# A two-layer GNN block on one core: layer 1's end moved into layer 1, block by block, and layer 2 in the same program in 14 chunks of 448 nodes

### Which function is being tuned?

```python
N, E = 6250, 206250                     # nodes; edges with self loops, sorted by dst
def gnn0(x, W1, b1, W2, b2):            # layers 1 and 2 of the text
    dis = rsqrt(max(deg, 1)); norm = dis[src] * dis[dst]
    h = relu(segment_sum((x @ W1)[src] * norm[:, None], dst) + b1)
    h = relu(segment_sum((h @ W2)[src] * norm[:, None], dst) + b2)
    return (x + h) * 0.5                # here too each node has one more edge, to itself
def gnn1(x):                            # the MLP
    agg = segment_sum(edge_attr_64, dst)          # 206250 x 64 -> 6250 x 64
    h = leaky_relu(concat([x, agg, u[0]]) @ w1 + c1)   # 256 wide
    h = leaky_relu(h @ w2 + c2)
    return h @ w3 + c3
h = relu(layernorm(x)); x = x + gnn0(h, ...)
h = relu(layernorm(x)); x = x + gnn1(h, ...)
```

### Which lines change?

All that follows the attribute phase becomes one program, written out without loops for the case of one round; the general case moves whole into the other arm of a branch.

- In the attribute phase `turn_nodes`, `keep` and their 13 stores go. ACT stores h node-major to `h_d` in 4 DMAs.
- The own edge becomes part of each block's product: 8 matmuls against an identity (`own`), 6 of 128 columns and 2 of 64, in the same PSUM sum. So a block is copied out by ACT (`take_block`) and DVE's `add_block` goes.
- Layer 1's end runs per block, two blocks behind the building: PE multiplies three or four node columns by W1 (`first_linear`) after group 2, DVE scales them and adds the bias before group 4 (`add_bias`), ACT applies relu and rounds after group 5 (`high`), DVE takes the low half before group 1 of the next block (`low`). The two halves lie over `total`, in place.
- The matrix is stored by SP, and only blocks 0 to 11. Blocks 12 and 13 stay in SBUF, and layer 2 starts with them (`TURN`).
- Layer 2 has 14 chunks of 448 nodes, 4 node columns of 112. `linear` now gives node-major rows, so the turning behind it and the loads of `h1T_d` and of the scales go. The output is relu(...)/2 added to x + h/2, which POOL prepares (`add_half`).

The core of the diff, in this order: ACT's stores of h, PE's turnings, the orders of blocks, SP's stores and loads, DVE's block, ACT's block, PE's product with the own edge, PE's block, and layer 2's chunks on PE.

```diff
-                    if i >= 1:
-                        keep(i - 1)
+                    if i % 4 == 0:
+                        c = max(k - 3 * TB, 0)
+                        act.wait_ge(s_h, i + 1)
+                        act.dma_start(h_d[c * P:(k + n) * P, :].rearrange("(c p) f -> p c f", p=P), h[:, c:k + n, :]
+                                      ).then_inc(s_h_d, 16)
...
-                    if 15 <= m < 15 + len(BATCH):
-                        turn_nodes(m - 15)
...
+        TURN = [NB - 2, NB - 1] + list(range(NB - 2))
+        DONE = [BN * b // P for b in range(NB + 1)]
...
+                    for b in range(NB - 2):
+                        sp.wait_ge(evicted, (b + 1) * WINDOWS)
+                        sp.dma_start(adj_d[:, :, b * BN:(b + 1) * BN], adj[:, b % 2, :, :]).then_inc(saved[b % 2], 16)
...
+                    for e in range(2, NB):
+                        sp.wait_ge(dense2_done, e - 1)
+                        sp.wait_ge(saved[TURN[e] % 2], 16 * (TURN[e] // 2 + 1))
+                        sp.dma_start(adj[:, e % 2, :, :], adj_d[:, :, TURN[e] * BN:(TURN[e] + 1) * BN]
+                                     ).then_inc(adj_ready[e % 2], 16)
+                        small_loads(e)
...
+                    for b in range(NB):
+                        for j in range(BG):
+                            if b == 1 and j == 1:
+                                vectors()
+                            if b >= 2 and j == 4:
+                                add_bias(b - 2)
+                            if b >= 3 and j == 1:
+                                low(b - 3)
+                            dve.wait_ge(codes_ready, b + 1)
...
+                            if b >= 2 and j == 1:
+                                take_block(b - 2)
+                            if b >= 2 and j == 5:
+                                high(b - 2)
...
+                def multiply(half, b, c, g, done):
+                    if c == HI - 1:
+                        own(half, b, g)
+                    for s in range(2):
+                        ins = nc.tensor.matmul(dense_p[:, half, 0:BN], g[:, c, s, :], adj[:, half, c, :],
+                                               start=(c == 0 and s == 0), stop=(c == HI - 1 and s == 1))
+                    if c == HI - 1:
+                        ins.then_inc(done, 1)
...
+                            if b >= 2 and j == 2:
+                                pe.wait_ge(taken, b - 1)
+                                first_linear(b - 2)
...
+                    for e in range(NB):
+                        if e >= 2:
+                            pe.wait_ge(adj_ready[e % 2], 16 * (e // 2))
+                            pe.wait_ge(tot_ready, e - 1)
+                        between = stages(e - 1, None) if e else []
+                        for c in range(HI):
+                            if e == 0 and c in DONE[:NB]:
+                                pe.wait_ge(lo_ready, DONE.index(c) + 1)
...
+                            multiply(e % 2, TURN[e], c, g2, dense2_done)
```

More of the change, by code:

```diff
@@ L13 @@
+import itertools
 from contextlib import ExitStack
@@ L820, in load_rounds @@
             return eng.value_load(rounds_i[0:1, 0:1], min_val=1, max_val=ROUNDS)
[L822 to L843, removed]
-                turned = sem(f"turned{layer}", ph)
-                codes_ready = sem(f"codes_ready{layer}", ph)
-                hot_ready = sem(f"hot_ready{layer}", ph)
-                built = sem(f"built{layer}", ph)
-                evicted = sem(f"evicted{layer}", ph)
-                saved = sem(f"saved{layer}", ph)
-                dense_done = sem(f"dense_done{layer}", ph)
-                taken = sem(f"taken{layer}", ph)
-                zeroed = sem(f"zeroed{layer}", ph)
-                block = ph.enter_context(nc.Block())
-                def either(eng, build):
-                    rounds = load_rounds(eng)
@@ new lines, in build @@
+        with ExitStack() as first:
+            code = sb("code", [P, 2, 2, BP, 2], F16, first)
+            st = sb("st", [P, 2, GU, UP, P], F16, first)
+        z1 = sb("z1", [P, M1, BN], F32)
+        a1 = sb("a1", [P, M1, BN], F32)
+        z2 = sb("z2", [P, M2, BN], F32)
+        a2 = sb("a2", [P, M2, BN], F32)
+        hT = sb("hT2", [P, BN], F32)
+        yT = sb("yT", [P, BN], F32)
+        hl = sb("hl", [P, GN4, F], F32)
+        xt = sb("xt", [P, 2, GN4, F], F32)
+        late = adj_all[:, 2 * HI * BN:2 * HI * BN + 2 * GU * UP * MV].bitcast(F32)
@@ L868, in _, with gpsimd @@
[L868 to L869 removed]
+                        self.s_start = sem("s_start_r2", ph)
+                        self.indices = sem("indices_r2", ph)
+                        self.relative = sem("relative_r2", ph)
+                        self.fetched = [sem(f"fetched_r2_{h}", ph) for h in range(2)]
+                def gpsimd(self, pool, rounds):
                     def fetch(r, i, h):
[L873 to L874 removed]
+                        gate(pool, self.turned, r * NB + i * 2 + (h + 1))
+                        fetch_codes(pool, start_1, start_i1, ql_1, self.indices, self.fetched, r, i, h)
@@ L958, in _ @@
-                    either(dve, build)
-                @block.scalar
-                def _(act):
+                        ).then_inc(self.taken, 1)
+                    dve.sem_inc(self.taken, 2)
+                    with dve.Fori(0, rounds) as r:
+                        with dve.Fori(0, 2) as b:
+                            with dve.Fori(0, BG) as j:
+                                group(r, b, j)
+                        with dve.Fori(2, NB) as b:
+                            with dve.Fori(0, 2) as j:
+                                group(r, b, j)
+                            add_block(r, b - 2)
+                            with dve.Fori(2, BG) as j:
+                                group(r, b, j)
+                        add_block(r, NB - 2)
+                        add_block(r, NB - 1)
```

1298 lines of the change are left out of this document (668 added, 630 removed).

### Where does the old version spend its time?

How to read it: one execution, slowest core, us unless ns; L and a number is a source line. 1 busy time by engine, 2 the same in 40 slices (tenths; PEclk the granted TensorE clock), 3 DMA queues, 4 the chain that set the end, 5 groups by cost and what they waited for, 6 DMA issues and landing times. The chain is left out here.

```text
span 1226.5 us, 29959 instructions
## 1 busy us (share of the span) xinstructions
PE 1087.3 (89%) x9678; PEld 713.1 (58%) x9679; DVE 721.1 (59%) x1190; ACT 603.0 (49%) x1353; POOL 273.8 (22%) x195
## 2 busy tenths in 40 slices
PE   4777999985799999999999995479999999999995
PEld 3766998984666666666666652244444444444442
DVE  4433876644999999999999935612333332223323
ACT  3989125613788888888888842401122211221222
POOL 3745000435594222222232003100000000000000
PEclk9977999986799999999999997779999999999997
DMA  6975789840356555555555569967677777777710
GB/s 221 312 246 170 251 273 331 282 137 17 116 185 204 189 193 192 193 192 193 192 193 192 192 202 282 337 196 237 216 233 237 230 233 246 240 237 246 245 42 17
DMA packets 227114, 255.86 MB, mean 209 GB/s; under 512 B 14106, under 2 KB 192399, under 8 KB 226920
## 3 DMA queue, kind: packets, MB, share of 16 engines
q1 hardware_dynamic: 112244, 147.77, 37.8%
q10 hardware_dynamic: 109828, 96.49, 24.4%
q0 software_dynamic: 4976, 10.71, 2.8%
HBM read 164.95 MB, written 90.00 MB: 208 GB/s over the span
## 5 line engine op out<-in xcount | busy, mean ns | idle before, releaser
L977 ACT CAST adj_all<-win_p 128x392 f32 x784 | 340.2, 499 | 55.2 <-issue 33.2
L1027 PEld LDWEIGHTS win_p<-adj_all,st 128*128 128x128 f16 x3136 | 214.4, 101 | 145.6 <-ACT adj_all L977 30.4
L1027 PE MATMUL win_p<-adj_all,st 128*128 128x98 f16 x3136 | 255.7, 212 | 23.9 <-ACT adj_all L977 17.3
L926 DVE TENSOR_TENSOR st<-iota_lo,code 128x2048 f16 x196 | 243.4, 1242 | 15.9 <-ACT code L966 8.1
L1589 PE MATMUL dense_p_b<-adj_all,g_hi 128*128 128x512 f16 (+1 forms) x637 | 231.3, 371 | 18.4 <-issue 18.0
L743 PE MATMUL agg_p<-ahot,arows 128*64 128x64 f32 x3240 | 216.7, 232 | 32.4 <-issue 24.3
L1042 PE MATMUL dense_p<-adj_all,g_hi 128*128 128x448 f16 x686 | 240.6, 351 | 1.4 <-DVE total L937 0.7
L1042 PE MATMUL dense_p<-adj_all,g_lo 128*128 128x448 f16 x686 | 241.2, 352 | 0.0
L743 PEld LDWEIGHTS agg_p<-ahot,arows 128*64 128x64 f32 x3240 | 209.5, 147 | 39.9 <-issue 38.9
L1589 PE MATMUL dense_p_b<-adj_all,g_lo 128*128 128x512 f16 (+1 forms) x637 | 231.1, 371 | 0.0
L926 DVE TENSOR_TENSOR adj_all<-iota_mv,code 128x1568 f16 x196 | 192.1, 980 | 0.0
(11 more groups left out here) (189 smaller groups left out, 883.4 us busy)
## 6 DMA issues: line engine op xcount, KB each, us to landing
adj_d<-adj_all ACTq DMA_DIRECT2D x14, 5488.0 KB, 19.5
adj_all<-adj_d SPq DMA_DIRECT2D x11, 6272.0 KB, 23.5
arows<-in_edge_attr_dram SPq DMA_DIRECT2D x45, 960.0 KB
adj_all<-adj_d ACTq DMA_DIRECT2D x1, 6272.0 KB, 35.3
disb<-dis_d SPq DMA_DIRECT2D x24, 256.0 KB, 5.3
arows<-in_edge_attr_dram SPq DMA_DIRECT2D x9, 640.0 KB
h<-in_x_dram ACTq DMA_DIRECT2D x4, 768.0 KB
hT_d<-hT ACTq DMA_DIRECT2D x12, 256.0 KB, 5.7
```

Of the source, the lines that this page charges most:

```text
L926: ins = nc.vector.tensor_tensor(hot[:, bass.ds((b * BG + j) % 2, 1), u, :, :] .rearrange("p a w (n t) -> p (a w) n t", t=2), iota[:, :].re ...
L977: nc.scalar.copy(adj[:, bass.ds(b % 2, 1), :, bass.ds(j * GN + k * WN, WN)] .rearrange("p b h d -> p (b h) d"), win_p[:, k % 4, 0:WP * MV] ...
L1027: ins = nc.tensor.matmul(win_p[:, k % 4, 0:WP * MV] .rearrange("p (h c t) -> p h c t", c=WP, t=PN)[:, :, c, :], st[:, odd, k // UW, pair, ...
```

### How fast was the old version?

| | |
|---|---|
| time, median of 3 runs | 1203.99 us |
| span of the profiled execution | 1226.5 us (its time outside the profiler is not given; it is 22.5 us over the median) |
| PE / PEld busy | 1087.3 us (89%) / 713.1 us (58%) |
| DVE / ACT / POOL busy | 721.1 (59%) / 603.0 (49%) / 273.8 (22%) |
| HBM read, written | 164.95 MB, 90.00 MB, 208 GB/s over the span |
| mean granted TensorE clock | 0.940 of full speed |

### Faster or slower?

The edit saved 4.6% of the run time.

The changed kernel takes 1146.66 us (median of 4 runs, 1146.45 to 1149.32), the kernel before 1203.8 us beside it: a ratio of 0.9535, 95% interval 0.9523 to 0.9548. Forecast were 1139.0 us, 1126 to 1170. So the gain is of the kind that was forecast, 57.1 us instead of 65, and the time is 7.7 us above the forecast. The profiled execution of the changed kernel has a span of 1147.5 us, 0.8 over the median (its time outside the profiler is 1149.32, the longest of the four); that of before stood 22.5 over its own, and the first experiment shows where.

What follows compares the result with a forecast made beforehand. PE was taken as the full engine in the attribute phase and layer 2, nearly balanced with DVE in layer 1, with idle seams between programs. Terms summed to -65.7 us, span 1160.8; less the profile's excess, 1139 us, range 1126 to 1170.

Steps and rivals of the forecast that it cites:

- 1 and 2, attribute phase and start: Before layer 1: removing transposes gains 6.4 us (0 to 8); entering through the rounds branch costs 1.5 us (0 to 5.6).
- 3, twelve blocks: Layer 1's blocks go from 30.5 to 31.0 us through own, linear and a wait for ACT: +6 us over 12.
- 4, codes of block 4: POOL's cast ends 8.1 us later, yet the codes stay hidden with 2 us to spare: +1 us (0 to 6).
- 5, last block's product: Layer 1's last product: own 0.44 and three linears 0.66 us, +1.1 us.
- 6, layer 1's end and seams: Between the layers: the stretch 740.70 to 803.50 goes, its work hidden in blocks or behind layer 2's first chunk: -62.8 us.
- 7, layer 2: Layer 2's products: 13 chunks of 28.5 us and a first of 20.0, 390.5 against 391.9 us before: -1.4 us.
- 8, tail: After layer 2's last product: -3.2 us up to the statistics, -1.5 us after them; -4.7 us (-2 to -6).
- hot operands late: Rival, layer 1: the sync at group 4 breaks DVE's lead, PE waits, blocks take 33.4 us: 1168 us; chance 0.14.
- POOL starves: Rival, layer 1: DVE keeps POOL out, codes take two to three blocks, PE waits: 1480 us, slower than before; chance 0.03.
- break-even: POOL chain per layer 1 block from which starving makes the kernel slower than before: 30.5 + 68/11 = 36.7 us.
- Loads late: Rival, layer 2: a 25 us load adds 1.4 us in each of 11 chunks: 1155 us; chance 0.10.

Runs made afterwards that it cites:

- the first experiment: The kernel before, unchanged, profiled once more: span 1204.3 us (one run, 1205.95).
- the second one: Second profile of the kernel before, unchanged: span 1204.3 us, layer 1 begins at 268.70 us instead of 290.46 in its first profile.

### Why was the prediction right, and where it was off?

Term by term, the changed kernel's profile against that of before (up to layer 1 the second one):

| term of the sum | forecast | measured |
|---|---|---|
| 1 and 2, attribute phase and start | -4.9 | -3.1 (-4.7 by the averages) |
| 3, twelve blocks | +6 | +4.2 |
| 4, codes of block 4 | +1 | +7.8 |
| 5, last block's product | +1.1 | -0.3 (what is left of layer 1's +11.7) |
| 6, layer 1's end and seams | -62.8 | -62.8 |
| 7, layer 2 | -1.4 | -1.4 |
| 8, tail | -4.7 | -1.6 |
| sum | -65.7 | -57.2 (the two spans: -56.8) |

1. **Attribute phase and start.** The mechanism was right, both sizes smaller: 4.8 us instead of 6.4 on average, and the entrance cost 8.30 against 8.25 us, nothing instead of 1.5. But the reason I gave for a small entrance doesn't hold. Without the branch the gap is 5.2 us shorter, and with only the order of the branches changed 4.5 us: so the entrance does cost that much. The program before had a gap as long at that place, from whatever cause (not tried), and so the cost didn't show as a difference. That my small figure did little harm to the sum is luck. The Trainium skill ("Runtime: NRT & Kernel Launch", Instruction fetch mechanics) says that a taken branch to code that isn't there yet has to fetch it. The gaps of 8.3 us with the jump and 3.1 without agree with it in sign; no run looks at the fetch itself, and the 12.0 and 12.4 us behind the same branch are not explained by it.
2. **Blocks.** 31.0 us forecast; they alternate between 30.57 (three linears) and 31.19 (four), 30.88 on average. The stall for ACT, 0.7 forecast, is 0.24 and 0.64, and the 1.07 at the block's start is gone. Blocks 0 and 1 became 1.9 us shorter together, which the sum did not have; so the last product alone cost about 1.6 where 1.1 was forecast. The run with the end apart, which keeps `own`, puts linear and stall at 1.38 us per block (30.88 less 29.50), where the two terms gave 1.46. The rival "hot operands late" did not come: from block 2 on PE waits for one-hots once, 0.8 us.
3. **Codes of block 4: this is the step that failed.** I had the starved cast right in kind and put it in the wrong place. I moved the end of one 33.77 us step by 8.1 us. In fact the cast slipped through at DVE's two short instructions of block 1 (`vectors`, which stand in the diff), which I had not looked at, and the indirect DMA behind it took the 41.29, up to DVE's wait for `linear` and the bias, not to a PSUM reader as such; and the subtraction, which before had found a free moment, lasted another 15.07 us, until DVE stood waiting for PE. I counted one long step where any of the five can be long. The bound of 6 us held for the wait itself (5.9) but not for what followed (1.9). The rival "POOL starves" had the mechanism in full, with far too long a chain behind it: later blocks have long steps too (between 399 and 474 us a cast of 12.5 and subtractions of 23.4 and 23.8), but the next block's five steps then took 9.7 us in all, and no delay reaches PE. Its break-even is slightly off: 1204 less 1139 is 65, not 68, which makes 36.4 us a block.
4. **Seam.** -62.8 as forecast, and two runs put back its two halves: layer 1's end in the open costs 41 us and gives 18 back in the blocks, and the reload of the first chunks with what it holds up on SP is 28 (PE's two waits) to 32 (the time). They add up to more than 62.8, so before the change they lay partly beside each other.
5. **Layer 2.** 390.5 us forecast, 390.5 measured (727.56 to 1118.1), chunks at 28.5. Loads are issued 3.9 us into a chunk (808.88, the chunk's first product at 805.0), where 4.9 was forecast, and land 20.5 to 22.2 later: 2.4 to 4.1 us to spare. "Loads late" needed 25 us for a load, and none took that.
6. **Tail.** To the statistics 3.70 us against 6.83: -3.1 (-3.2 forecast, though the terms named there, 3.9 less four times 0.28, make -2.8). The part that should scale with the columns gave 0.4 instead of 1.5 up to the last sum (12.13 us against 12.51). Its granted clock averaged 0.74 where before had 0.81, and PE waits for ACT and DVE between the products; which share each has was not tried. And from POOL's last issue to the end of the span stand 6.9 us instead of 4.3. Removing the general case didn't change that; its cause stays open.

### What carries over to other kernels?

When DVE runs long two-input instructions back to back, a POOL instruction beside it may last until DVE waits or runs a tiny instruction; put a tiny one (0.14 us) where POOL must get through, and count every POOL step as one that can be long. Removing stalls on one engine can starve another that lived on them, so try such edits together. To end a layer inside the loop of its blocks is worth its price if the engines' slack takes most of it, and the data that the next layer wants first should stay where it is: the reload costs its own length and whatever is queued behind it.

### What I had not expected of the hardware

- An indirect DMA on POOL lasted 41.29 us at its issue beside DVE's one-hots, 5 us with a tiny DVE instruction every 4 us, and 0.93 to 1.0 when DVE was waiting or in the bias.
- SP's issue of a small load took 13 to 16 us behind transfers of 5.5 MB, instead of 0.4 to 0.5.
- The start of the same code, behind the same branch, took PE 8.2 to 8.7 us in seven kernels and 12.0 and 12.4 in two that only had more instructions ahead of it; 3.7 with the common case first, 3.1 with no branch.
- One profiled execution was 22 us longer than the others for PE gaps of up to 1.8 us in a single phase, while the runs beside it were not.
